# One-core gated cross-attention and mixture of experts: mask fetches and second-norm transposes moved, score banks in pairs, experts inside both branches

## The chip, the cores and the metric

The program runs on one core of a Trainium2 chip. The metric is device time in microseconds (us) of one execution; the profile is of one such execution.

## The reference

```python
x = x + tanh(g_xattn[0]) * xattn(layernorm(x), ctx, mask)       # 8 batches, 256 queries, 512 keys, width 128
    # q, k, v = projections; 16 heads of 8; scores / sqrt(8); masked softmax over keys; times v; output projection
x = x + tanh(g_ffn[0]) * ffn(layernorm(x))
    # probs = softmax(h @ router_w + router_b); top 4 of 16, weights renormalised
    # out = sum over experts of (gelu(h @ w1e + b1e) @ w2e + b2e) * weight_e       # 128 -> 256 -> 128
```

All data is fp32. The masks of these inputs are all ones.

## The kernel before

**Attention.** The kernel writes every engine's instruction stream by hand and ties the streams together with semaphores. A turn is one batch of 256 queries; the eight turns b = 0 to 7 have 32 units each (`UNITS`): 4 groups of 4 heads, and in each group 2 x 4 pieces. In step j of turn b TensorE (PE) does, in this order:

- `scores_t` (L1019) of unit u = 32b + j: the transposed scores of one head, two matmuls of 128x256 into one bank of `st` (three banks, 3 to 5), with minus the maxima already added in `q_shift`. ScalarE (ACT) takes the exponential of that bank into `probs` (L504).
- `scores` (L1004) of unit u + 20 (`LEAD`): the plain scores of one head, one matmul of 128x512 into one bank of `sc` (three banks, 0 to 2). VectorE (DVE) takes their row maximum (`row_max`, L676). After 16 units `minus_max` splits the maxima, PE transposes them (`transpose_max`, L978), and `shift` (L700) makes the `q_shift` that later `scores_t` read.
- in half of the steps `values` (L1033), 8 records of `probs` times `v_one` into bank 6.
- in some steps one small task that passes through bank 7: `transpose_heads` (L944), `transpose_attn` (L950) and `project_o` (L956, j = 15) of batch b-1; `project_k` (L933, j = 17), `transpose_xn` (L924) and `project_q` (L929) of batch b+2; `project_v` (L937, j = 19) of batch b+1; and for the second norm of batch b-1 `transpose_x1` (L963 and L965, j = 25) and `route`, the router's logits (L971, j = 27). `passing` lets each wait until the result of the task before it, by the table `TURN`, has been taken from bank 7.

**Second norm.** After `project_o`, DVE writes `x1` (`residual`, L718) and makes its statistics at j = 16 to 19 (L647 to L658). GpSimd (POOL) runs `ln_x1`: twelve tiny Newton steps (L404 to L410), then the two normalised tiles `xn2` (L415). These are what `transpose_x1` waits for. ACT copies the result out (L522, L523), and POOL splits it in two halves (`h_halves`, L421 and L423). POOL works in order, and in turn b the order is `x_plus_bo(b-1)`, `bias_t(b+1)`, `ln_x(b+2)`, `bias_q(b+2)` (L356), `ln_x1(b-1)`, `h_halves(b-1)`, then one expert's weights (L429, L431).

**Masks.** `bias_q(b+2)` turns the fetched mask bytes `maskq_u8` into bias values. It runs whether or not the mask is used. SyncE (SP) fetches both masks of batch b+2 (`mask_q` L251, `mask_t` L257) behind `queries_to_scratch(b+2)` (L224), which waits for the queries of j = 23 and 24.

**Branch.** At the start the kernel sums all masks. `attention(masked=False)` stands in one branch body and `attention(masked=True)`, with an added mask matmul in front of every score, in a second one behind it. Both bodies end ahead of the code for the rest, and the first is taken with these inputs.

**The tail and the experts.** After the loops PE finishes the last group's `values`, takes batch 7 through heads, projection, second norm and router (`route`, DVE's `router(1)`, `transpose_weights` L988), and meanwhile starts the experts: a unit is `hidden` (L1119 to L1121, six matmuls of 128x512), GELU on ACT (L583), the token weights on DVE (`weigh`, L849), a high half on ACT (L589), a low half on DVE (`lo_half`, L853) or POOL (L468), and `output` (L1132, six matmuls). There are 64 units. The first 16 (`FIRST`) go over four experts and the first or second half of the tokens, so that units 0 to 7 need only batches 0 to 3; from unit 8 on batch 7's result is needed. Router weights go to DRAM and come back broadcast (`cw_first`, semaphores `ld_first`). After unit 8 the steady state is reached, one unit in 12 matmuls.

## Time and profile before

| what | value |
|---|---|
| median of 3 runs | 584.27 us (583.96 to 586.5) |
| the profiled execution | 582.76 us, span 580.6 us, mean granted TensorE clock 0.898 |
| PE busy | 481.0 us (83%) |
| DVE busy | 407.6 us (70%) |
| ACT busy | 324.3 us (56%) |
| POOL busy | 155.4 us (27%) |

The span is from the first to the last instruction. The profiled execution takes 2.2 us more than its span, and 1.5 us less than the median. Matmuls overlap: two records of 0.40 us can start 0.23 us apart, so for PE the distance between starts is what counts. A PE record's end is modelled. PEld is the loading of the stationary operand.

### The profile page before, as it was taken

Reading aid. Unit: us, or ns where it says so; the run is one execution under the profiler, and the core shown is the slowest. Engines: PE = TensorE matmul, PEld = TensorE weight load, DVE = VectorE, ACT = ScalarE, POOL = GpSimd, SP = SyncE. Lnnn points to the kernel's source line nnn. Section 1 sums busy time; section 2 is a strip of 40 time slices with the busy share of each in tenths; the row PEclk is TensorE's granted clock in tenths of the full one; section 3 lists DMA queues with packets and bytes.
Section 4 is the critical chain, followed back from the end, with each engine's and each line's share of the span. In section 5 each row is a group of like instructions: output and inputs, shape, how many; then the busy total and the mean of one; then the engine's idle time right before and its main releaser. Section 6 shows DMA issues by size and latency. Waiting matters only on the chain.

```text
span 580.6 us, 8248 instructions
## 1 busy us (share of the span) xinstructions
PE 481.0 (83%) x2908; PEld 326.8 (56%) x2908; DVE 407.6 (70%) x694; ACT 324.3 (56%) x481; POOL 155.4 (27%) x245
## 2 busy tenths in 40 slices
PE   4497997499299299299479998568999999999996
PEld 2254664266166156156246655346787777777784
DVE  5499686187087178268348775049899999999997
ACT  2335565166166156256346666155677777777773
POOL 7210030510430350250160405055042233224200
PEclk9569899599699689789879998788999999999999
DMA  8791433133132222321402200500412422342211
GB/s 258 195 242 51 119 91 109 28 91 92 45 109 77 61 74 74 99 55 38 117 18 70 60 1 2 151 1 1 149 72 91 160 113 90 115 157 91 90 74 72
DMA packets 34475, 52.40 MB, mean 90 GB/s; under 512 B 9104, under 2 KB 20768, under 8 KB 32704
## 3 DMA queue, kind: packets, MB, share of 16 engines
q1 hardware_dynamic: 33040, 51.04, 28.7%
q10 hardware_dynamic: 1392, 0.80, 0.6%
q8 instruction: 26, 0.43, 0.3%
q14 instruction: 17, 0.14, 0.1%
HBM read 41.20 MB, written 11.40 MB: 91 GB/s over the span
## 4 chain that ended last, share of the span: by engine, by line
PE 67%; DVE 13%; POOL 7%; issue 5%; DMA 3%; ACT 2%; SPq 2%; ACTq 0%; DVEq 0%; POOLq 0%
PE banks L1019 13%; PE banks L1033 12%; PE banks L1132 12%; PE banks L1004 9%; PE banks L1119 4%; PE banks L1120 4%; PE banks L1121 4%; DVE maxes L676 3%; DVE k_pad L853 3%; POOL xn L415 2%; DMA maskq_u<-in_maskq 2%; DVE probs L849 2%; PE banks L944 1%; SPq L224 1%; PE banks L937 1%
## 5 line engine op out<-in xcount | busy, mean ns | idle before, releaser
L676 DVE TENSOR_REDUCE maxes<-banks 128x1 f32<-128x512 f32 x256 | 166.9, 685 | 108.6 <-PE banks L1004 108.5
L504 ACT ACTIVATE probs<-banks 128x512 f32<-128x512 f32 x256 | 143.7, 598 | 80.9 <-PE banks L1019 79.8
L1019 PE MATMUL banks<-q_shift,k_pad 128*128 128x256 f32 x512 | 124.0, 327 | 0.2 <-DVE q_shift L700 0.2
L1019 PEld LDWEIGHTS banks<-q_shift,k_pad 128*128 128x128 f32 x512 | 87.7, 198 | 44.8 <-ACT probs L504 28.8
L1004 PE MATMUL banks<-k_pad,q_stack 128*128 128x512 f32 x256 | 108.1, 435 | 1.9 <-DVE all_kept L801 1.9
L1132 PE MATMUL banks<-k_pad,w_hi 128*128 128x512 f32 x256 | 93.9, 409 | 1.8 <-DVE k_pad L853 1.3
L1033 PE MATMUL banks<-probs,v_one 128*32 128x256 f32 x1024 | 86.9, 410 | 4.9 <-issue 4.9
L849 DVE TENSOR_TENSOR probs<-probs,v_one 128x1024 f32<-128x1024 f32 x64 | 81.3, 1272 | 10.5 <-ACT probs L583 3.3
L853 DVE TENSOR_TENSOR k_pad<-probs,k_pad 128x1024 fp32r<-128x1024 f32 x61 | 86.7, 1421 | 1.4 <-ACT k_pad L589 0.7
L589 ACT ACTIVATE k_pad<-probs 128x1024 fp32r<-128x1024 f32 x64 | 68.0, 1063 | 29.0 <-PE banks L1132 21.9
L583 ACT ACTIVATE probs<-banks,b 128x1024 f32<-128x1024 f32 x64 | 71.5, 1119 | 17.0 <-PE banks L1121 17.0
L1132 PEld LDWEIGHTS banks<-k_pad,w_hi 128*128 128x128 f32 x256 | 49.2, 192 | 17.7 <-DVE k_pad L853 5.5
L963 PE MATMUL banks<-ident,xn 128*128 128x128 f32 x16 | 4.7, 387 | 64.1 <-POOL xn L415 64.1
L1004 PEld LDWEIGHTS banks<-k_pad,q_stack 128*128 128x128 f32 x256 | 52.2, 205 | 7.2 <-DVE maxes L676 4.3
L356 POOL TENSOR_SCALAR maskq<-maskq_u 128x1024 bf16<-128x1024 uint8 x8 | 8.4, 1046 | 176.3 <-DMA maskq_u<-in_maskq 176.3
L1132 PE MATMUL banks<-k_pad,w_lo 128*128 128x512 f32 x128 | 51.6, 403 | 0.0
L1119 PE MATMUL banks<-h_lo,w_hi 128*128 128x512 f32 x128 | 51.5, 403 | 0.0
L1120 PE MATMUL banks<-h_hi,w_lo 128*128 128x512 f32 x128 | 51.0, 398 | 0.0
L1121 PE MATMUL banks<-h_hi,w_hi 128*128 128x512 f32 x128 | 50.9, 397 | 0.0
L429 POOL TENSOR_SCALAR w_hi<-w_raw 128x512 fp32r<-128x512 f32 x16 | 17.8, 1112 | 105.5 <-DMA w_raw<-in_experts 77.7
L1033 PEld LDWEIGHTS banks<-probs,v_one 128*32 128x32 f32 x1024 | 21.0, 111 | 38.2 <-issue 37.1
L522 ACT ACTIVATE xn_t<-banks 128x256 f32<-128x256 f32 x8 | 3.1, 384 | 70.1 <-PE banks L965 70.1
(120 smaller groups left out, 483.3 us busy)
## 6 DMA issues: line engine op xcount, KB each, us to landing
v_one<-expert_weights SPq DMA_DIRECT2D x12, 1024.0 KB, 4.5
k_pad<-k_rows SPq DMA_DIRECT2D x128, 64.0 KB, 1.9
k_rows<-k_hi SPq DMA_DIRECT2D x16, 256.0 KB, 3.1
q_stack<-q_rows SPq DMA_DIRECT2D x32, 128.0 KB, 2.8
w_raw<-in_experts SPq DMA_DIRECT2D x16, 256.0 KB, 4.7
v_one<-expert_weights SPq DMA_DIRECT2D x8, 512.0 KB, 4.9
ctx_t<-in_ctx_t SPq DMA_DIRECT2D x8, 256.0 KB, 2.7
k_rows<-k_lo SPq DMA_DIRECT2D x8, 256.0 KB, 3.0
```

The lines of the kernel that those rows point to most:

```text
L504: act.activation(probs[:, kt:kt + 2, i, :], st[u % 3].rearrange("p (k q) -> p k q", k=2), ACT.Exp, scale=SCALE).then_inc(exp_done, 1)
L583: act.activation(gel[k % 2], hid[k % 2].rearrange("p a c -> p (a c)"), ACT.Gelu, bias=b1[:, e, k % 2:k % 2 + 1]).then_inc(gelu_ok, 1)
L676: dve.tensor_reduce(maxes[:, b % 2, qt, g, i:i + 1], sc[n % 3], AX_X, ALU.max).then_inc(max_done, 1)
L849: dve.tensor_tensor(gw[k % 2], gel[k % 2], weights, ALU.mult).then_inc(gw_ok, 1)
L853: dve.tensor_tensor(g_lo[:, v % 2, :], gw[v % 2], g_hi[:, v % 2, :].bitcast(F32), ALU.subtract).then_inc(g_lo_ok, 1)
L1004: pe.matmul(sc[n % 3], q_stack[:, b % 2, g, qt * P:(qt + 1) * P], k_pad[s][:, i, :], start=not masked, stop=True).then_inc(sc_full, 1)
L1019: last = pe.matmul(st[u % 3][:, s * NQ:(s + 1) * NQ], k_pad[u // 8 % KBUFS][:, i, (kt + s) * P:(kt + s + 1) * P], q_shift[:, u // 16 % 2, ...
L1033: last = pe.matmul(ov[R * i:R * (i + 1), :], v_one[:, b % 2, kt, HG * i + g, :], probs[:, kt, i, :], start=kt == 0, stop=kt == KT - 1)
L1119: pe.matmul(hid[k % 2][:, c, :], w_hi[:, n, w], h_lo[:, h], start=True, stop=False)
L1120: pe.matmul(hid[k % 2][:, c, :], w_lo[:, n, w], h_hi[:, h], start=False, stop=False)
L1121: last = pe.matmul(hid[k % 2][:, c, :], w_hi[:, n, w], h_hi[:, h], start=False, stop=True)
L1132: last = pe.matmul(out, wt[:, n, w], gt[:, k % 2, g], start=False, stop=True, skip_group_check=True)
```

## The change

- SP fetches the masks of batch b+2 at the start of turn b, ahead of the key loads.
- `transpose_x1` and `route` of batch b-2 are done in turn b at j = 1 and 3 (before: batch b-1 at j = 25 and 27), with ACT's copy at j = 1, DVE's `logits_out` at j = 3 and POOL's `h_halves(b-2)` moved with them. Batch 6's are done in turn 7 at j = 26 and 28. POOL's order in a turn becomes `x_plus_bo(b-1)`, `ln_x(b+2)`, `h_halves(b-2)`, `bias_t(b+1)`, `bias_q(b+2)`, weights, `ln_x1(b-1)`. A list `ORDER` takes the place of `TURN`.
- `sc` becomes two pairs of banks (0 and 1, 2 and 3). PE writes two units' scores one after the other in even steps, and DVE takes both maxima in one instruction of 128x1024.
- `st` has two banks (4 and 5) in place of three: `scores_t(u)` waits for the exponential of u-2, before for that of u-3.
- `transpose_max` of j = 29 is at j = 28, and its `shift` at 29 in place of 30.
- The tail and all experts are a function `experts` that stands in both branch bodies. The tail's order is new: unit 0's `hidden` comes first, outputs and GELUs come earlier, `first_weigh(0)` stands ahead of the last `residual`, and POOL makes one low half (unit 3) in place of three.

```diff
@@ sync
             for b in range(B - 1):
+                if b + 2 < B:
+                    mask_q(b + 2)
+                    mask_t(b + 2)
                 pad_keys(G * (b + 1) + 1)
...
                     queries_to_scratch(b + 2)
-                    mask_q(b + 2)
-                    mask_t(b + 2)
                     pad_keys(G * (b + 2))
@@ gpsimd
                 if b:
                     x_plus_bo(b - 1)
+                if b + 2 < B:
+                    ln_x(b + 2)
+                if b >= 2:
+                    h_halves(b - 2)
                 if b + 1 < B:
                     bias_t(b + 1)
                 if b + 2 < B:
-                    ln_x(b + 2)
                     bias_q(b + 2)
+                if 2 <= b < 2 + EARLY_E:
+                    weight_halves(b - 2)
                 if b:
                     ln_x1(b - 1)
-                    h_halves(b - 1)
-                if 2 <= b < 2 + EARLY_E:
-                    weight_halves(b - 2)
@@ banks
-        sc = [banks[:, n, :] for n in (0, 1, 2)]
-        st = [banks[:, n, :] for n in (3, 4, 5)]
+        sc = [banks[:, 0:2, :], banks[:, 2:4, :]]
+        st = [banks[:, n, :] for n in (4, 5)]
@@ row_max
-                dve.wait_ge(sc_full, n + 1)
-                dve.tensor_reduce(maxes[:, b % 2, qt, g, i:i + 1], sc[n % 3], AX_X, ALU.max).then_inc(max_done, 1)
+                dve.wait_ge(sc_full, n // 2 + 1)
+                dve.tensor_reduce(maxes[:, b % 2, qt, g, i:i + 2], sc[n // 2 % 2], AX_X, ALU.max).then_inc(max_done, 1)
@@ scores
-                wait(pe, max_done, n - 2)
+                if n % 2 == 0:
+                    wait(pe, max_done, n // 2 - 1)
@@ scores_t
-                wait(pe, exp_done, u - 2)
+                wait(pe, exp_done, u - 1)
@@ attention, PE
                         scores_t(u, masked)
-                        if u + LEAD < B * UNITS:
+                        if u % 2 == 0 and u + LEAD < B * UNITS:
                             scores(u + LEAD, masked)
+                            scores(u + LEAD + 1, masked)
...
+                        if b >= 2:
+                            if j == 1:
+                                transpose_x1(b - 2, passing("x1_t", b - 2))
+                            if j == 3:
+                                route(b - 2, passing("logits", b - 2))
...
-                            if j == 25:
-                                transpose_x1(b - 1, passing("x1_t", b - 1))
-                            if j == 27:
-                                route(b - 1, passing("logits", b - 1))
@@ end of vector's stream for attention
             normalise(B - 1, 1)
+            first_weigh(0)
             residual(B - 1)
             for step in range(4):
                 x1_statistics(B - 1, step)
-            first_weigh(0)
+            lo_half(0)
             first_weigh(1)
+            first_weigh(2)
+            lo_half(1)
+            first_weigh(3)
             logits_out(B - 1)
-            router(1, lambda: (lo_half(0), first_weigh(2)), lambda: first_weigh(3))
-            first_weigh(POOLS)
+            router(1, lambda: lo_half(2), lambda: first_weigh(4))
@@ end of PE's stream
+                hidden(*unit(0))
+                values(last_n, 2)
+                values(last_n, 3)
+                transpose_heads(B - 1, 0, passing("heads_t0", B - 1))
+                transpose_heads(B - 1, 1, bank_of("heads_t1", B - 1))
+                hidden(*unit(1))
+                transpose_attn(B - 1, passing("attn_t", B - 1))
+                sum_b2(0)
+                project_o(B - 1, bank_of("wo", B - 1))
+                hidden(*unit(2))
+                output(*unit(0))
+                hidden(*unit(3))
+                output(*unit(1))
+                transpose_x1(B - 1, passing("x1_t", B - 1))
+                hidden(*unit(4))
+                route(B - 1, bank_of("logits", B - 1))
...
             with pe.If(kept > 0):
                 attention(masked=False)
+                experts()
             with pe.If(kept < 1):
                 attention(masked=True)
+                experts()
```

**TensorE, where the second norm of one batch is transposed.** The rows are PE's own instructions; `ident,xn` with ln2_done is the normalised half of `transpose_x1`. In the kernel before they stand in turn 2 at j = 24 and 25:

```order
L1019 MATMUL banks<-q_shift,k_pad 128x256 [waits exp_done]
L1019 MATMUL banks<-q_shift,k_pad 128x256
L1004 MATMUL banks<-k_pad,q_stack 128x512 [waits max_done]
L1019 MATMUL banks<-q_shift,k_pad 128x256 [waits exp_done]
L1019 MATMUL banks<-q_shift,k_pad 128x256
L1004 MATMUL banks<-k_pad,q_stack 128x512 [waits max_done]
L963 MATMUL banks<-ident,xn 128x128 [waits ln2_done,qlo_ok]
L963 MATMUL banks<-ident,xn 128x128
L965 MATMUL banks<-ident,x 128x128 x2
L1019 MATMUL banks<-q_shift,k_pad 128x256 [waits exp_done]
```

In the changed kernel the same batch's are in turn 3 at j = 0 and 1:

```order
L1035 MATMUL banks<-q_shift,k_pad 128x256 [waits exp_done,qshift_ok]
L1035 MATMUL banks<-q_shift,k_pad 128x256
L1018 MATMUL banks<-k_pad,q_stack 128x512 [waits max_done]
L1018 MATMUL banks<-k_pad,q_stack 128x512
L1035 MATMUL banks<-q_shift,k_pad 128x256 [waits exp_done]
L1035 MATMUL banks<-q_shift,k_pad 128x256
L975 MATMUL banks<-ident,xn 128x128 [waits ln2_done,qshift_ok]
L975 MATMUL banks<-ident,xn 128x128
L977 MATMUL banks<-ident,x 128x128 x2
L1035 MATMUL banks<-q_shift,k_pad 128x256 [waits exp_done]
```

The transposes moved eight steps back, into the next turn, and the two score matmuls now stand side by side behind one wait for a maximum.

**GpSimd, the middle of a turn.** The rows are POOL's own, of turn 3; `xn<-x_sb` is the first norm (`ln_x`), `maskq` is `bias_q`, `rstd` the first of the Newton steps of `ln_x1`. Before:

```order
L383 TENSOR_TENSOR x_bo<-x_bo,dead 128x256 [waits xbo_step]
L364 TENSOR_SCALAR maskt<-maskt_u 128x1024 [waits maskt_ok,st_full,ld_maskt0]
L395 TENSOR_SCALAR xn<-x_sb,meanvar,rstd 128x128 [waits xnt_full]
L395 TENSOR_SCALAR xn<-x_sb,meanvar,rstd 128x128
L356 TENSOR_SCALAR maskq<-maskq_u 128x1024 [waits maskq_ok,max_done,ld_maskq1]
L404 TENSOR_TENSOR rstd<-rstd 128x2 [waits ln2_y]
```

Now:

```order
L400 TENSOR_TENSOR x_bo<-x_bo,dead 128x256 [waits xbo_step]
L412 TENSOR_SCALAR xn<-x_sb,meanvar,rstd 128x128 [waits xnt_full]
L412 TENSOR_SCALAR xn<-x_sb,meanvar,rstd 128x128
L438 CAST h_hi<-xn_t 128x256 [waits xn2t_ok]
L440 TENSOR_TENSOR h_lo<-xn_t,h_hi 128x256 [waits hhi_ok]
L381 TENSOR_SCALAR maskt<-maskt_u 128x1024 [waits maskt_ok,st_full,ld_maskt0]
L373 TENSOR_SCALAR maskq<-maskq_u 128x1024 [waits maskq_ok,max_done,ld_maskq1]
L446 TENSOR_SCALAR w_hi<-w_raw 128x512 [waits ld_exp1]
L448 TENSOR_TENSOR w_lo<-w_raw,w_hi 128x512 [waits w_hi_ok]
L421 TENSOR_TENSOR rstd<-rstd 128x2 [waits ln2_y]
```

The mask bias still stands ahead of the Newton steps; the split of the batch before last and one expert's weights came in between.

## Rows read from the trace of the kernel before

**Rows 1.** The page, part 2: granted clock of TensorE in 40 slices of 14.5 us.
```profile
PEclk9569899599699689789879998788999999999999
```
**Rows 2.** Waits of the whole run: who waited for whom: us in total, times, longest.
```profile
PE banks L963 <- POOL xn L415: 64.1, 8, 11.9
```
**Rows 3.** Timeline of SP and POOL, turn 2: start, us, engine, line.
```profile
147.03 0.60 SPq L251 DMA_DIRECT2D maskq_u<-in_maskq  x1
149.53 1.05 POOL L356 TENSOR_SCALAR maskq<-maskq_u 128x1024 bf16<-128x1024 uint8 x1 [28.62 <-DMA maskq_u<-in_maskq]
...
154.10 1.59 POOL L415 TENSOR_SCALAR xn<-x,meanvar,rstd 128x128 f32<-128x128 f32 x2
```
**Rows 4.** Timeline of DVE and PE in turn 2, up to and past the stall.
```profile
138.56 0.16 DVE L658 TENSOR_SCALAR rstd<-rstd 128x2 int32<-128x2 int32 x1
144.07 0.39 PE L1004 MATMUL banks<-k_pad,q_stack 128*128 128x512 f32 x1
155.83 0.66 PE L963 MATMUL banks<-ident,xn 128*128 128x128 f32 x2 [11.37 <-POOL xn L415]
158.72 0.51 PE L1019 MATMUL banks<-q_shift,k_pad 128*128 128x256 f32 x2
```
**Rows 5.** The same steps of PE in turn 6.
```profile
327.45 0.41 PE L963 MATMUL banks<-ident,xn 128*128 128x128 f32 x2 [0.37 <-POOL xn L415]
329.05 0.51 PE L1019 MATMUL banks<-q_shift,k_pad 128*128 128x256 f32 x2
```
**Rows 6.** The chain of waits, project_o of turns 1 and 6: start, us, what.
```profile
87.66 0.64 PE banks L956 x4
317.78 0.66 PE banks L956 x4
```
**Rows 7.** Stretches: PE, PEld, DVE, ACT, POOL busy (count), granted clock, DMA share, GB/s.
```profile
303.00:334.00 31.00, 30.63 (x254) 19.39 (x258) 24.31 (x55) 20.37 (x40) 7.50 (x22) 1.00 0.27 69
155.80:159.00 3.20, 3.17 (x17) 1.95 (x18) 0.69 (x1) 1.15 (x3) 1.51 (x3) 0.55 0.00 0
```
**Rows 8.** Groups by line, the maxima: count | busy us, mean ns | idle before, releaser.
```profile
L676 DVE TENSOR_REDUCE maxes<-banks 128x1 f32<-128x512 f32 x256 | 166.9, 685 | 108.6 <-PE banks L1004 108.5
```
**Rows 9.** Timeline of PE and ACT in turn 2: unit j = 20 and its exponential.
```profile
139.23 0.48 PE L1019 MATMUL banks<-q_shift,k_pad 128*128 128x256 f32 x2
140.00 1.08 ACT L504 ACTIVATE probs<-banks 128x512 f32<-128x512 f32 x2
```
**Rows 10.** Timeline: steps without values, then a unit behind values and its exponential.
```profile
122.98 0.40 PE L1004 MATMUL banks<-k_pad,q_stack 128*128 128x512 f32 x1
123.22 0.40 PE L1019 MATMUL banks<-q_shift,k_pad 128*128 128x256 f32 x2
...
124.35 0.50 PE L1019 MATMUL banks<-q_shift,k_pad 128*128 128x256 f32 x2
124.69 0.39 PE L1004 MATMUL banks<-k_pad,q_stack 128*128 128x512 f32 x1
124.89 0.60 ACT L504 ACTIVATE probs<-banks 128x512 f32<-128x512 f32 x1 [0.60 <-PE banks L1019]
```
**Rows 11.** The chain of waits, the tail.
```profile
364.28 1.76 issue
...
366.68 3.08 issue
...
396.47 2.42 DVE rt L758
```
**Rows 12.** Timeline of DVE, POOL and PE in the tail.
```profile
377.71 0.48 DVE L718 SCALAR_TENSOR_TENSOR x<-banks,tgates,x_bo 128x256 f32<-128x256 f32 x1 [1.72 <-PE banks L956]
...
379.44 2.36 DVE L849 TENSOR_TENSOR probs<-probs,v_one 128x1024 f32<-128x1024 f32 x2
379.49 1.23 POOL L404 TENSOR_TENSOR rstd<-rstd 128x2 f32<-128x2 f32 x1 [18.05 <-DVE rstd L658]
412.63 0.50 PE L1119 MATMUL banks<-h_lo,w_hi 128*128 128x512 f32 x1
```

More of the change, by code:

```diff
@@ L841, in _ @@
                     if b == B - 1 and j == 28:
-                        weights_out(0, [banks[:, 0, :], banks[:, 1, :]])
+                        logits_out(b - 1)
+                    if b == B - 1 and j == 30:
+                        weights_out(0, [banks[:, 2, :], banks[:, 7, :]])
             def weigh(v, k, weights):
@@ L899, in taken @@
                         "q": qlo_ok, "x1_t": x1t_ok, "logits": lg_ok}[task], b + 1
-            def exists(task, b):
-                if task == "max_t":
-                    return 1 <= b < HALVES
-                return {"k": 2, "q": 2, "xn_t": 2, "v": 1}.get(task, 0) <= b < B
             def passing(task, b):
-                turn, at = next((n, k) for n in range(B) for k, (name, ahead) in enumerate(TURN)
-                                if name == task and b == (2 * n if task == "max_t" else n) + ahead)
-                for k in range(turn * len(TURN) + at - 1, -1, -1):
-                    name, ahead = TURN[k % len(TURN)]
-                    n = k // len(TURN)
-                    other = (2 * n if name == "max_t" else n) + ahead
-                    if exists(name, other):
-                        pe.wait_ge(*taken(name, other))
-                        break
-                else:
-                    pe.wait_ge(qshift_ok, 1)
+                at = ORDER.index((task, b))
+                pe.wait_ge(*(taken(*ORDER[at - 1]) if at else (qshift_ok, 1)))
                 return bank_of(task, b)
@@ L1000, in scores @@
                     pe.wait_ge(ld_k[s], 64 * (n // 8 // KBUFS + 1))
-                wait(pe, max_done, n - 2)
+                if n % 2 == 0:
+                    wait(pe, max_done, n // 2 - 1)
+                bank = sc[n // 2 % 2][:, n % 2, :]
                 if masked:
-                    pe.matmul(sc[n % 3], ident_b[:, :], maskq[:, b % 2, qt, :], start=True, stop=False)
-                pe.matmul(sc[n % 3], q_stack[:, b % 2, g, qt * P:(qt + 1) * P], k_pad[s][:, i, :],
-                          start=not masked, stop=True).then_inc(sc_full, 1)
+                    pe.matmul(bank, ident_b[:, :], maskq[:, b % 2, qt, :], start=True, stop=False)
+                last = pe.matmul(bank, q_stack[:, b % 2, g, qt * P:(qt + 1) * P], k_pad[s][:, i, :],
+                                 start=not masked, stop=True)
+                if n % 2:
+                    last.then_inc(sc_full, 1)
             def scores_t(u, masked):
@@ L1104, in _ @@
             pe.wait_ge(flag_ok, 1)
-            kept = pe.value_load(all_kept[0:1, 0:1])
-            with pe.If(kept > 0):
-                attention(masked=False)
-            with pe.If(kept < 1):
-                attention(masked=True)
             def hidden(v, k, e):
@@ L1181 @@
+            kept = pe.value_load(all_kept[0:1, 0:1])
+            with pe.If(kept > 0):
+                attention(masked=False)
+                experts()
+            with pe.If(kept < 1):
+                attention(masked=True)
+                experts()
 def kernel(x, ctx_1024, mask_BxSxS2_bf1, g_xattn, g_ffn, L0_xattn_Wq, L0_xattn_bq, L0_xattn_Wk, L0_xattn_bk,
```

156 lines of the change are left out of this document (83 added, 73 removed).

## The prediction
> **What bounds the kernel now.** I began with the granted clock in 40 slices [rows 1], because PE is busy for 83% of the span and a fall of the clock tells where it was not. From the third turn on every third slice or so is low, and the last 170 us, the steady experts, stand at full clock. Then the table of waits: PE stands for 64.1 us at L963, the transposes of the second norm, and what it waits for is POOL's `xn` [rows 2]. Eight waits: one in turn 6 of 0.4 us [rows 5], two in turn 7 and the tail of 5.8 together, and in turns 1 to 5 one each, of 11.4 [rows 4] to 11.9 us [rows 2], 57.9 us in all. Then the timeline of one such turn shows who is late. DVE has its part of the norm ready at 138.72 [rows 4]. POOL begins the Newton steps only behind the mask bias, and that waits for the mask: SP issues the mask behind the queries at 147.03, POOL makes the bias at 149.53 and is through with `xn` at 155.69 [rows 3]. PE has stopped since 144.4 and goes on at 155.83 [rows 4]. All behind it in PE's stream, which neither DVE nor ACT can do without, stands too. In turn 6, where no mask is fetched, the same place costs 0.4 us, and the stretch from 303 to 334 has a clock of 1.00 and PE busy for 30.63 of 31 us [rows 5, 7]. So an undisturbed turn is bound by PE's own stream, with DVE at 24.3 and ACT at 20.4 us of 31 [rows 7].
>
> **1. The stall goes.** Two edits take it away, and either might nearly do alone. With the mask there early, POOL needs 5.1 us from the end of the bias (150.58) to the end of `xn` (155.69) [rows 3], so from 138.72 it is ready at about 143.8, against 144.4 where PE wants it. With the transposes at j = 1 of the next turn there are some eight more steps of slack. What hides POOL's work from now on is a quarter of a turn, about 8 us against 5.1; the split of batch b-2 and one expert's weights now stand ahead of it, but their inputs are there before DVE's statistics are. SP has the masks' two issues, 0.60 us each [rows 3], ahead of the key load, for which it waits at that point anyway. Gain: 57.9 us of waits. After each stall PE's records are slow: the steps from the transposes to the next `scores_t` behind `values` take 2.89 us in turn 2 at a clock of 0.55 [rows 4, 7] and 1.60 us in turn 6 [rows 5]. That is 1.3 us more, five times: 6.5 us. Together **-64.4 us**. As a test: the five intervals between the projections of turns 1 and 6 are 230.1 us, 46.0 each [rows 6]; less 12.9 this gives 33.1 us for a turn. The moved tasks cost PE the same as before.
>
> **2. Two banks for the exponentials.** Nothing of this shows in the trace before, so I walk through it. Behind `values`, an exponential starts 0.54 us after its unit (124.35 to 124.89) and takes 0.60: its bank is free 1.14 us after the unit's start [rows 10]. In a pair of steps without `values` PE does the unit (0.34 us, as here behind `values`), two scores and the next unit (0.24 each, 122.98 to 123.22) [rows 10] and wants the bank back after 1.05. So it waits some 0.15 us and then loads its weights uncovered for 0.1: 0.25. A turn has eight such pairs. In three of them a task at the odd step covers it, in three a short transpose leaves 0.1, two stay at 0.25. Where ACT first does another task the exponential is later, 0.77 us after its unit at j = 20 [rows 9], and likewise at j = 24: 0.4 and 0.3 more. With the maximum in pairs the `shift` at j = 14 stands behind 1.2 us in place of 0.7 and reaches PE 0.3 later. Sum 0.5 + 0.3 + 0.7 + 0.3 = 1.8 us a turn, for turns 0 to 5; 1.0 for the two last, which lack tasks: **+12.8 us**. Ends: 0, if PE's tasks cover all, and 0.60, one whole exponential, at each of 64 pairs: 38 us. I stay near the walk, since all its terms are rows of this trace.
>
> **3. Maxima in pairs.** 256 instructions of 0.685 us become 128 [rows 8]. Two tensor operations of 128x1024 take 2.36 us [rows 12], so 1.18 each is one end, and twice 0.685, nothing saved, the other. I take 1.2: 175 us become 154. PE's 31 us turn covers DVE either way, so this is worth 0 as long as PE binds. The cover would be gone only if a turn of PE came under DVE's 24 us [rows 7]. Four banks for scores against three let PE run a step further ahead; in turn 0, where DVE is held by statistics, PE waits for k_lo, not for a bank: 0.
>
> **4. Turn 7.** Its wait, part of the 5.8 us above, and the slow records behind it mostly stay, since the transposes are only one step later: **-0.7** (0 to -3).
>
> **5. The tail.** From the branch (364.28) to the first matmul of unit 8 (412.63) are 48.4 us [rows 11, 12]. All of batch 7 hangs on the last `values`, and these stand behind two stretches in which PE's queue gets no instructions, 1.76 + 3.08 = 4.8 us [rows 11]. With the experts in the branch body they go. Against that, unit 0 now goes first: six matmuls of 0.24, 1.4 us. `first_weigh(0)` stands ahead of the residual and needs router weights that come back from DRAM; both inputs are there at much the same time, and it holds the residual up by less than its own 1.2 us. The residual was at 377.71, 13.4 us behind the branch [rows 12]; I put it at 9.3, a gain of 4.1. From there to unit 8: DVE has four large operations in a row beside POOL's Newton steps. One that overlapped such an operation took 1.23 us [rows 12] where twelve and `xn` take 5.1 without; I give 3 us back for some three to five of them. The router is rid of two of POOL's low halves, beside which one of its steps took 2.42 us [rows 11]: 3 us. PE has one more output, 1.4 us, done by then. One of the two stretches of slow records goes, 1.3 as in part 1. 4.1 - 3 + 3 + 1.4 + 1.3 = 6.8: **-7 us** (-2, if the Newton steps cost all that the router gains; -12, if they cost nothing). The Trainium skill, SBUF — State Buffer, section Who interferes with whom, says that VectorE and GpSimd contend for a port pair that one of them holds for a whole instruction. By this rule each of the twelve steps could be held for an operation of 1.2 us and the tail would gain about 2 us in place of 7, the sum being 529 (an estimate from that page).
>
> **6. The end.** Behind the last output PE now has to pass the masked body, at a price of 1.8 to 4.8 us by the branch of before [rows 11]. Most of it runs beside the last `x_t` and the output's way to DRAM: **+0.5** (0 to 4.8, if none does).
>
> **Sum.** -64.4 + 12.8 + 0 - 0.7 - 7 + 0.5 = -58.8 us against the profiled execution of 582.76, that is **524 us**. The profiled one is 1.5 us under the median of 584.27, which is small against the bounds.
>
> **Rivals.**
> - **A: the two banks bind.** Each pair waits for a whole exponential: 38 us in place of 12.8, 549 us. For it: ACT works in order, and four of its tasks a turn stand between two exponentials. Against: ACT is busy for 20 of 31 us [rows 7].
> - **B: another wait takes the stall's place.** At j = 1 to 3 PE now waits for ACT's copy and DVE's `shift`, POOL's split waits for that copy with the mask bias behind it. Half the stall left, 29 us: 553 us. Against: each of these is ready steps ahead.
> - **C: slower, by the clock.** If the short waits of term 2 keep the granted clock at its lower level (1.2 in place of 2.4 GHz), PE's work takes 2.89/1.60 = 1.8 times as long [rows 4, 5], some 27 us more per turn of 33. The gain of 59 us is used up when the clock is low in 59/216 = 27% of the eight turns; at half of them it is 524 + 108 = 632 us. Against: the clock is 1.00 from 303 to 334 with waits of a few tenths in it [rows 7]. The Trainium skill, TensorE: Matmul & The Clock Gate, section A second HAM failure mode, describes just this, a clock that swings because PE is idle for moments between groups while PSUM banks rotate.
> - **D: the change doesn't do what it says.** The mask bias still waits for the maxima of its batch (j = 11); were the Newton steps late all the same by as much, and the tail no shorter, it stays at 583.
> - **E: all covered.** No new wait, tail at its best: 582.8 - 64.4 - 1 - 12 = 505 us.
>
> **How the numbers follow.** The forecast 0.76, A 0.10, B 0.04, C 0.03, D 0.01, E 0.06. The forecast's own bounds: 3 in place of 12.8 and -12 in place of -7 give 509; 25, -2 and +4.8 give 546. I take 508 to 541, which holds the forecast's case but its upper edge and a part of A and E. A measurement tells 0.5% (2.9 us) from no change; only C is slower, D is the same: faster 0.96, same 0.01, slower 0.03.
>
> **What would show it.** Right: no wait at the second norm's transposes in turns 1 to 6, a clock near 1.0 from 80 us on, projections 34 to 36 us apart, small waits of `scores_t` for L504's successor, maxima of about 1.2 us, no long issue stretch before the last heads, but one at the end. Wrong: projections over 37 us apart, a clock under 0.9 in a turn, POOL again waiting for a mask while DVE's guess is ready, or a tail as long as before.

## The result

The changed kernel takes 528.71 us (median of 4 runs, 528.28 to 529.03) against 584.33 of the kernel before on the same chip (583.96 to 586.5): ratio 0.904, 95% interval 0.902 to 0.906. The profiled execution is the one of 528.28 us, with a span of 526.2. The forecast was 524, range 508 to 541.

The page of the changed kernel, part 2, the granted clock in 40 slices, now of 13.2 us:

```profile
PEclk9559799999999999999999999789999999999999
```

The low slices from the third turn on [rows 1] are gone. Low are now only the start and one place in the tail. The waits of the whole run (who waited for whom, us, times, longest):

```profile
PEld banks L1035 <- ACT probs L524: 27.5, 75, 0.7
PEld banks L1049 <- ACT probs L524: 5.9, 16, 0.4
PE banks L1149 <- DVE k_pad L878: 8.7, 6, 3.2
```

PE no longer waits for POOL's `xn` in the turns; the 64.1 us of [rows 2] have become one wait of 3.4 us in the tail. The timeline of turn 2 shows why. SP and POOL first, then PE (three dots stand for rows left out):

```profile
113.57 0.43 SPq L267 DMA_DIRECT2D maskq_u<-in_maskq  x1
...
122.75 1.04 POOL L373 TENSOR_SCALAR maskq<-maskq_u 128x1024 bf16<-128x1024 uint8 x1 [7.84 <-issue]
...
132.42 0.20 POOL L421 TENSOR_TENSOR rstd<-rstd 128x2 f32<-128x2 f32 x1 [6.57 <-DVE rstd L679]
...
135.84 1.59 POOL L432 TENSOR_SCALAR xn<-x,meanvar,rstd 128x128 f32<-128x128 f32 x2
```

```profile
127.07 0.71 PE L968 MATMUL banks<-wqkvo,attn_t 128*128 128x128 f32 x4 [0.34 <-DVE q_shift L721]
132.32 1.16 PE L949 MATMUL banks<-wqkvo,ctx_t 128*128 128x128 f32 x8 [0.47 <-DVE k_lo L688]
146.04 0.38 PE L975 MATMUL banks<-ident,xn 128*128 128x128 f32 x2
```

SP issues the mask 13.5 us ahead of the projection of turn 2 (127.07), where before it was 13.4 us behind it [rows 3, with the projection at 133.62]: 27 us sooner. POOL stands ready for DVE's guess, the first value of the Newton steps (it waits 6.57 us for it, where before the guess had lain ready for POOL [rows 3, 4]), is through at 137.4, and PE takes `xn` at 146.04: 8.6 us of slack. Two small waits for DVE are all that PE's matmuls show in this stretch. Busy time and granted clock over most of turn 2 to 3, to be read against [rows 7]:

```profile
143.00:176.00 33.00, 31.96 (x256) 19.27 (x254) 24.45 (x37) 21.30 (x41) 12.66 (x27) 1.00 0.36 99
```

Full clock, and PE busy for 97%. The maxima by line, in place of [rows 8]:

```profile
L697 DVE TENSOR_REDUCE maxes<-banks 128x2 f32<-128x1024 f32 x128 | 155.6, 1222 | 52.2 <-PE banks L1018 50.6
```

The difference of the two profiled executions by stretch of PE's timeline. The projections of turns 1, 6 and 7 (L956 before, L968 now) start at 87.6, 317.7 and 348.5 before and at 92.5, 265.4 and 297.2 now; the last `values` of the loop at 363.57 and 311.65; the last matmul at 576.04 and 520.11.

| stretch | before | now | difference | forecast |
|---|---|---|---|---|
| start to projection of turn 1 | 87.6 | 92.5 | +4.9 | +2.7 |
| five intervals to turn 6 | 230.1 | 172.9 | -57.2 | -55.4 |
| turn 6 to 7 | 30.8 | 31.8 | +1.0 | +1.0 |
| to the loop's last `values` | 15.1 | 14.5 | -0.6 | -0.7 |
| to the last matmul | 212.5 | 208.5 | -4.0 | -7 |
| to the end of the span | 4.6 | 6.1 | +1.5 | +0.5 |

The last column gives each stretch its terms of the forecast, and term 2 by the number of turns in it. The stretches give -54.4 us, as the spans do (580.6 and 526.2), and the profiled executions differ by 582.76 - 528.28 = 54.5. The forecast of -58.8 was met in the turns; it missed at the start, in the tail and at the end.

The tail in rows of DVE, POOL and PE (the transposes of the last batch's second norm, the router, and the place where output 4 of the experts stands):

```profile
320.71 0.48 DVE L739 SCALAR_TENSOR_TENSOR x<-banks,tgates,x_bo 128x256 f32<-128x256 f32 x1 [1.62 <-PE banks L968]
...
322.31 1.22 DVE L878 TENSOR_TENSOR k_pad<-probs,k_pad 128x1024 fp32r<-128x1024 f32 x1
323.45 2.35 DVE L874 TENSOR_TENSOR probs<-probs,v_one 128x1024 f32<-128x1024 f32 x2
...
335.36 0.19 DVE L745 TENSOR_TENSOR logits<-banks,rows 128x32 f32<-128x32 f32 x1 [6.26 <-PE banks L983]
...
340.30 2.46 DVE L779 TENSOR_TENSOR rt<-rt,top 128x128 f32<-128x128 f32 x1
...
346.75 1.28 DVE L796 COPY x_sb<-banks 16x512 f32<-16x512 f32 x2 [0.70 <-PE banks L1000]
347.96 1.20 DVE L874 TENSOR_TENSOR probs<-probs,v_one 128x1024 f32<-128x1024 f32 x1
349.09 1.21 DVE L878 TENSOR_TENSOR k_pad<-probs,k_pad 128x1024 fp32r<-128x1024 f32 x1
```

```profile
322.49 1.10 POOL L421 TENSOR_TENSOR rstd<-rstd 128x2 f32<-128x2 f32 x1 [10.48 <-DVE rstd L679]
323.66 1.06 POOL L423 TENSOR_TENSOR rstd<-rstd 128x2 f32<-128x2 f32 x1
324.81 1.07 POOL L425 TENSOR_SCALAR rstd<-rstd 128x2 f32<-128x2 f32 x1
325.97 1.11 POOL L427 TENSOR_TENSOR rstd<-rstd 128x2 f32<-128x2 f32 x1
327.16 0.19 POOL L421 TENSOR_TENSOR rstd<-rstd 128x2 f32<-128x2 f32 x1
```

```profile
332.13 0.41 PE L975 MATMUL banks<-ident,xn 128*128 128x128 f32 x2 [3.38 <-POOL xn L432]
...
346.11 1.04 PE L1000 MATMUL banks<-ident,rt 128*16 128x128 f32 x8 [0.43 <-DVE rt L790]
350.35 0.69 PE L1149 MATMUL banks<-k_pad,w_hi 128*128 128x512 f32 x1 [3.20 <-DVE k_pad L878]
```

The Newton steps of POOL take 1.1 us while DVE has its operations of 1.2 us, and 0.2 us without; five of the twelve are long. The router's step at 340.30, which takes 0.3 us elsewhere, stands beside the one low half that POOL still makes (340.06, 2.55 us). Behind the weights' transposes (346.11) stands a wait that the forecast didn't have: output 4 waits 3.20 us for its low half, which DVE does only behind the weights' copies and the weighting of unit 5.

### The profile page after: what moved, and what is told of

Its sections match the earlier page's. It is cut to its first block, busy times and chain, and to the rows that moved or that the text cites. A ratio compares the mean times of both kernels' runs of the same rounds, so it can differ in the third digit from the quotient of the medians.

```text
span 526.2 us, 8121 instructions
## 1 busy us (share of the span) xinstructions
PE 476.6 (91%) x2908; PEld 321.9 (61%) x2908; DVE 400.0 (76%) x568; ACT 328.9 (62%) x481; POOL 151.0 (29%) x243
## 4 chain that ended last, share of the span: by engine, by line
PE 73%; DVE 13%; issue 5%; ACT 3%; DMA 2%; POOL 2%; SPq 1%; DVEq 0%; ACTq 0%; POOLq 0%
PE banks L1149 14%; PE banks L1035 14%; PE banks L1049 11%; PE banks L1018 10%; PE banks L1136 5%; PE banks L1137 5%; PE banks L1138 5%; DVE maxes L697 4%; DVE k_pad L878 2%; PE banks L949 2%; PE banks L956 2%; DVE probs L874 1%; ACT probs L524 1%; PE banks L968 1%; DVE q_shift L721 1%
## 5 line engine op out<-in xcount | busy, mean ns | idle before, releaser
L524 ACT ACTIVATE probs<-banks 128x512 f32<-128x512 f32 x256 | 149.4, 598 | 95.5 <-PE banks L1035 90.0
L697 DVE TENSOR_REDUCE maxes<-banks 128x2 f32<-128x1024 f32 x128 | 155.6, 1222 | 52.2 <-PE banks L1018 50.6
L1035 PEld LDWEIGHTS banks<-q_shift,k_pad 128*128 128x128 f32 x512 | 82.5, 192 | 52.3 <-ACT probs L524 27.5
L1018 PE MATMUL banks<-k_pad,q_stack 128*128 128x512 f32 x256 | 87.0, 425 | 3.3 <-DMA q_stack<-q_rows 1.9
L878 DVE TENSOR_TENSOR k_pad<-probs,k_pad 128x1024 fp32r<-128x1024 f32 x63 | 89.3, 1418 | 0.8 <-ACT k_pad L610 0.7
L1049 PE MATMUL banks<-probs,v_one 128*32 128x256 f32 x1024 | 81.8, 392 | 0.0
L1018 PEld LDWEIGHTS banks<-k_pad,q_stack 128*128 128x128 f32 x256 | 42.3, 203 | 8.2 <-DVE maxes L697 4.0
L1049 PEld LDWEIGHTS banks<-probs,v_one 128*32 128x32 f32 x1024 | 20.3, 108 | 31.2 <-issue 15.9
L448 POOL TENSOR_TENSOR w_lo<-w_raw,w_hi 128x512 fp32r<-128x512 f32 x16 | 30.8, 1927 | 1.3
L1136 PEld LDWEIGHTS banks<-h_lo,w_hi 128*128 128x128 f32 x128 | 24.4, 190 | 7.0 <-issue 1.2
L421 POOL TENSOR_TENSOR rstd<-rstd 128x2 f32<-128x2 f32 x24 | 5.6, 231 | 78.2 <-DVE rstd L679 77.0
```

Of the source, the lines that this page charges most:

```text
L524: act.activation(probs[:, kt:kt + 2, i, :], st[u % 2].rearrange("p (k q) -> p k q", k=2), ACT.Exp, scale=SCALE).then_inc(exp_done, 1)
L697: dve.tensor_reduce(maxes[:, b % 2, qt, g, i:i + 2], sc[n // 2 % 2], AX_X, ALU.max).then_inc(max_done, 1)
L878: dve.tensor_tensor(g_lo[:, v % 2, :], gw[v % 2], g_hi[:, v % 2, :].bitcast(F32), ALU.subtract).then_inc(g_lo_ok, 1)
L1018: last = pe.matmul(bank, q_stack[:, b % 2, g, qt * P:(qt + 1) * P], k_pad[s][:, i, :], start=not masked, stop=True)
L1035: last = pe.matmul(st[u % 2][:, s * NQ:(s + 1) * NQ], k_pad[u // 8 % KBUFS][:, i, (kt + s) * P:(kt + s + 1) * P], q_shift[:, u // 16 % 2, ...
L1049: last = pe.matmul(ov[R * i:R * (i + 1), :], v_one[:, b % 2, kt, HG * i + g, :], probs[:, kt, i, :], start=kt == 0, stop=kt == KT - 1)
```

## Experiments

The runs of e1 to e4 share one chip, e5 to e8 another, e9 and e10 a third; the kernel before took 584.79, 586.62 and 585.79 us there. The changed kernel was timed only beside the 584.33 us of the result, so a difference between its median and that of an experiment carries the differences between chips, up to 2.3 us for the kernel before. For small differences the stretches of the profiled executions are given beside the medians, and they decide.

### e1: the early masks alone

```diff
--- before
+++ e1
             for b in range(B - 1):
+                if b + 2 < B:
+                    mask_q(b + 2)
+                    mask_t(b + 2)
                 pad_keys(G * (b + 1) + 1)
...
                     queries_to_scratch(b + 2)
-                    mask_q(b + 2)
-                    mask_t(b + 2)
```

> The kernel before with one edit of the change: SP issues the two mask fetches as the turn begins. Everything else is as before, so the second norm's transposes still stand in the turn of their own batch. Theory of the prediction: POOL has its mask bias done before the statistics come at about 138.7, needs 5.1 us for the Newton steps and xn and is ready at 143.8, before the transposes want it at 144.4; so the stall goes whole or all but a few tenths, 57.9 us of waits and up to 6.5 of slow clock: 518 to 525 us, ratio about 0.89 to 0.90. Rival: the early mask only shortens the stall, because the bias itself waits for the maxima of its batch and POOL's Newton steps are slowed beside DVE; then 2 to 6 us a turn stay, 535 to 555 us, and the move of the transposes to the next turn is what takes the rest.

Measured: 525.15 us, ratio 0.898 (0.896 to 0.901). Two mask issues moved ahead are 59.6 us, more than the whole change with its 55.6. POOL and PE of turn 2:

```profile
131.42 1.58 POOL L416 TENSOR_SCALAR xn<-x,meanvar,rstd 128x128 f32<-128x128 f32 x2
```

```profile
134.39 0.44 PE L964 MATMUL banks<-ident,xn 128*128 128x128 f32 x2 [0.70 <-DVE q_lo L663]
...
139.66 0.44 PE L979 MATMUL banks<-ident,neg_m 128*128 128x128 f32 x2 [0.76 <-DVE logits L725]
```

`xn` is there at 133.0 and PE takes it at 134.39, held up by 0.7 us by DVE and no longer by POOL. So the margin was 0.7 us; it was thin, and enough. But the five intervals of the projections are 34.6 us on average (88.96 to 261.79; the three in the middle are 34.9), not 33.1: with the stall gone, two waits for DVE of 0.7 to 0.8 us a turn come to light. The first theory holds, at the upper edge of its 518 to 525 us, with these two waits as the larger part of what it missed.

### e2: the transposes a turn on, the masks late

The changed kernel with `mask_q` and `mask_t` back behind `queries_to_scratch` (the edit of e1 the other way).

> The changed kernel with the mask fetches back at their old place behind the queries; the transposes stay a turn on. Theory: the transposes at j = 1 stand about 19 us behind the projection, and POOL's xn behind the late mask about 22 to 25 us behind it, so some 3 to 6 us per turn of stall come back in turns 1 to 5 with slow records behind it: 545 to 560 us, PE waiting for POOL's xn or for ACT's copy of it. Rival: putting the transposes off is enough by itself; the late mask is then hidden too and the time is that of the changed kernel, 528 to 530 us.

Measured: 575.34 us, ratio 0.984 (0.982 to 0.986). Both theories missed: putting the transposes off by 8 us gives almost nothing. POOL and PE of turn 2 to 3, where the projection of turn 2 was at 135.56:

```profile
153.58 1.04 POOL L372 TENSOR_SCALAR maskq<-maskq_u 128x1024 bf16<-128x1024 uint8 x1 [31.12 <-DMA maskq_u<-in_maskq]
154.71 0.62 POOL L445 TENSOR_SCALAR w_hi<-w_raw 128x512 fp32r<-128x512 f32 x1
155.41 1.26 POOL L447 TENSOR_TENSOR w_lo<-w_raw,w_hi 128x512 fp32r<-128x512 f32 x1
...
160.04 1.58 POOL L431 TENSOR_SCALAR xn<-x,meanvar,rstd 128x128 f32<-128x128 f32 x2
```

```profile
161.77 0.66 PE L974 MATMUL banks<-ident,xn 128*128 128x128 f32 x2 [7.07 <-POOL xn L431]
```

PE wants `xn` 19.1 us behind the projection where before it was 10.8 [rows 4] behind 133.6, 8.3 later. But POOL is through 26.1 us behind it, where before it was 22.1 [rows 3]: 4.0 later, since the mask bias comes at 18.0 in place of 15.9 and a weight split of 1.9 us now stands between it and the Newton steps. Of the stall of 11.4 us in this turn remain 7.1; over the five turns 57.9 us of waits become 32.3. Yet the five intervals (44.1 us each in place of 46.0) are only 9.6 us shorter, not 25.6. The banks take 5.9 back in them (e3, below). The other 10 us are slow records: behind the stall of 6.71 us in turn 3 to 4 the granted clock is 0.50 from 205 to 213 us, where in the kernel before, behind one of 11.59, it is 0.50 from 201.5 to 206 and 1.00 again from 207. A shorter stall was followed by a longer slow stretch; why is not shown.

### e3 and e4: the banks

e3 is the changed kernel with three single banks each for maxima and exponentials, as before. e4 keeps the two exponential banks of the change and takes single banks for the maxima only.

```diff
--- changed
+++ e3
-        sc = [banks[:, 0:2, :], banks[:, 2:4, :]]
-        st = [banks[:, n, :] for n in (4, 5)]
+        sc = [banks[:, n, :] for n in (0, 1, 2)]
+        st = [banks[:, n, :] for n in (3, 4, 5)]
...
-                wait(pe, exp_done, u - 1)
+                wait(pe, exp_done, u - 2)
```

> The changed kernel with the banks of before: three single ones for the maxima, three for the exponentials; all else as changed. Theory of the prediction: two exponential banks cost 1.8 us a turn in turns 0 to 5 and 1.0 in the two last, 12.8 us, and turn time goes from 34.6 to about 33: 515 to 519 us. Rival 1: the waits at the exponential banks are slack that DVE's and the tasks' waits would take instead; then 526 to 530 us. Rival 2: the single maxima bring DVE up to 24 us of 33 again and waits for maxima appear, time 522 to 526.

> The changed kernel with two banks for the exponentials, but three single ones for the maxima (one bank lies idle). If the cost of the banks is all the exponentials', as in the prediction, the time is that of the changed kernel, 527 to 530 us. If the maxima in pairs have a price or a gain of their own, it shows here: under 525 us, pairing costs (PE waits for a pair of 1.22 us at a time); over 531 us, pairing had helped by keeping DVE free.

Measured: e3 517.34 us, ratio 0.885 (0.884 to 0.887); e4 524.49, ratio 0.896 (0.894 to 0.898). So the banks cost 11.4 us in all, of which 7.2 fall to the exponentials (e4 less e3) and 4.2 to the pairs (changed less e4, whose four runs lie between 523.02 and 527.4). The theory for e3 holds (515 to 519), and of the cases named for e4 the one in which pairing costs. In the profiled executions the projection of batch 7 comes at 308.85 (e3), 317.28 (e4) and 319.96 us (changed). That of e4 is the slowest of its runs and is 0.8 us late already ahead of the first scores, at the projection of the first queries (20.71, where the others have 19.94 and 20.00). Counted from there it is 7.7 us for the exponentials and 3.4 for the pairs, near the medians. The five intervals of the projections are 33.4, 34.2 and 34.6 us on average. Waits of PE's weight loads for an exponential, first in e3, then in e4:

```profile
PEld banks L1031 <- ACT probs L524: 23.5, 57, 0.4
```

```profile
PEld banks L1031 <- ACT probs L524: 33.9, 85, 0.7
```

28 more waits and 10.4 us more. With three banks there are such waits too, and the kernel before has 28.8 us of them; part of a weight load's wait passes beside matmuls, so these sums are not lost time. With pairs the sum is the same (27.5 + 5.9), so what pairs add is not a wait for exponentials. What they add in turn 0 shows at the start: the first `scores_t` comes 16.9 us behind the first queries' projection in the changed kernel and 16.2 behind it in e3 and in e4. There PE waits for maxima four times, the longest time here:

```profile
25.81 2.35 PE L1018 MATMUL banks<-k_pad,q_stack 128*128 128x512 f32 x4 [0.53 <-DVE maxes L697]
```

A pair of maxima takes 1.22 us in one piece, where the first of two single ones frees its bank after 0.68.

### e5: the low half ahead of the weights

```diff
--- changed
+++ e5
-            weights_out(1, acc[2:4])
             dve.wait_ge(g_lo_ok, POOL_UNIT + 1)
-            for v in range(5, len(FIRST)):
+            lo_half(4)
+            weights_out(1, acc[2:4])
+            first_weigh(5)
+            for v in range(6, len(FIRST)):
```

> The changed kernel with one order altered on VectorE in the tail: unit 4's low half stands ahead of the copies of the router's weights and of unit 5's weighting. In the changed kernel output 4 waits 3.20 us for that low half at 350.35 and the records behind it are slow. Theory: this wait is new to the changed kernel and is what ate the missing 3 us of the forecast for the tail; 2.5 to 4 us go, 524.7 to 526.2. Rival: the wait only moves to the next output or to the sum over the second half, since VectorE has the same work in all; then under 1 us, 527.7 to 528.7.

Measured: 526.16 us, 2.5 less than the changed kernel; the spans are 523.5 and 526.2. From the weights' transposes to the sum over the second half it is 7.4 us (346.07 to 353.47) in place of 10.2, and 6.7 before. The wait of 3.20 us is gone with the slow records behind it; a shorter one of 1.62 comes in at the next output, so that the rival is right in a part:

```profile
351.88 0.50 PE L1151 MATMUL banks<-k_pad,w_hi 128*128 128x512 f32 x1 [1.62 <-DVE k_pad L878]
```

The net is 2.8 us in this stretch, and the last matmul comes 2.7 us sooner behind the projection of batch 7 (197.4 in place of 200.2). The first theory holds: the 3 us missing in the tail are this one wait.

### e6: the experts once, behind the branch

> The changed kernel with the experts once, behind both branch bodies, as before; all else as changed. Theory: PE's queue again gets no instructions behind the branch for 1.8 + 3.1 us ahead of the last values, and the jump over the second body at the end goes: +4.8 in the tail, -1.5 at the end, so 531 to 533 us. Rival 1: with unit 0 now first behind the branch, part of the gap is covered by it and by VectorE's other work, +1 to +2: 529 to 531. Rival 2: no difference, 528 to 529: then the gap was never on the path.

Measured: 534.3 us (531.05 to 535.45), 5.6 more than the changed kernel. The chain of waits has the two stretches without instructions again:

```profile
312.56 3.19 issue
...
317.80 1.47 issue
```

With them the projection of batch 7 is at 327.16 in place of 319.96, 7.2 us later, of which 0.3 is there a turn before; everything behind it keeps its distance (the last matmul 200.1 us later in both), and the end is 1.5 shorter. So the experts in both bodies gain 6.9 in the tail, more than the 4.7 of the stretches: the records between them are slow (`values` 1.93 us in place of 1.07). The theory has the mechanism, and its 531 to 533 us lack these records.

### e7: VectorE clear of the Newton steps

One line: DVE waits for POOL's last Newton step ahead of `lo_half(0)`.

> The changed kernel, in which VectorE waits in the tail for GpSimd's last Newton step before it does unit 0's low half. Of the twelve steps in the changed kernel five took 1.06 to 1.14 us beside VectorE's 1.2 us operations and seven about 0.2. Theory: a large VectorE operation holds GpSimd's small one for its own length; with VectorE clear all twelve take 0.19 to 0.23 us, xn ends 4.4 us earlier, at about 327.6 in place of 332.0, and the time changes by little, since VectorE's four operations come some 3.5 us later: -1 to +3 us, 527.5 to 531.5. Rival: the long steps are cold starts or semaphore delays of GpSimd after 10 us of idling; then the first steps stay near 1.1 us although VectorE is clear.

Measured: 528.5 us (528.13 to 529.21), no difference. The timeline of POOL:

```profile
322.59 0.20 POOL L421 TENSOR_TENSOR rstd<-rstd 128x2 f32<-128x2 f32 x1 [10.47 <-DVE rstd L679]
...
325.72 0.20 POOL L427 TENSOR_TENSOR rstd<-rstd 128x2 f32<-128x2 f32 x1
326.02 5.32 POOL L432 TENSOR_SCALAR xn<-x,meanvar,rstd 128x128 f32<-128x128 f32 x2
```

All twelve steps take 0.20 to 0.22 us and end at 325.9 in place of 330.3. What was held was held by DVE's operations, not by a cold start. But the theory forgot the two operations of `xn` behind them. Now DVE's large operations run beside those, and the two take 5.32 us in place of 1.59; `xn` ends at 331.3, 0.6 earlier than in the changed kernel. The holding moved from one place to the next. PE takes `xn` at 332.84 without a wait, 0.7 us later than in the changed kernel with its wait of 3.38, as outputs 0 and 1 ahead of it now come later. So the held steps alone did not set the time.

### e8: the last norm on VectorE

```diff
--- changed
+++ e8
 (POOL)
-            ln_x1(B - 1)
...
 (DVE)
+            last_norm()
             lo_half(0)
             first_weigh(1)
             first_weigh(2)
-            lo_half(1)
-            first_weigh(3)
             logits_out(B - 1)
-            router(1, lambda: lo_half(2), lambda: first_weigh(4))
+            router(1, lambda: lo_half(1), lambda: first_weigh(3))
+            lo_half(2)
+            first_weigh(4)
...
 (PE)
                 hidden(*unit(2))
-                output(*unit(0))
-                hidden(*unit(3))
-                output(*unit(1))
                 transpose_x1(B - 1, passing("x1_t", B - 1))
+                hidden(*unit(3))
...
                 route(B - 1, bank_of("logits", B - 1))
+                output(*unit(0))
```

`last_norm` is POOL's code with its last two operations of a step in one, as DVE's first norm has it.

> The changed kernel with the last batch's Newton steps and xn on VectorE itself (nine small operations of about 0.25 and two of 0.25 in place of GpSimd's 9.7 us), the second norm's transposes and the router logits ahead of outputs 0 and 1 on PE, ScalarE's copies with them, and two more of the low halves and weightings laid into the router. Theory: the tail from the last values to the end is set by the chain residual, norm, transposes, router, so it shortens by the 4.4 us of held steps and more: logits on VectorE at 328 to 330 in place of 335.4, 4 to 9 us less in all, 520 to 525. Rival: the tail is bound by the sum of VectorE's work (eleven operations of 1.2 us and the router), of which nothing goes: 0 to 2 us less, 526.5 to 529.

Measured: 522.92 us (521.03 to 524.25), 5.8 less than the changed kernel. DVE:

```profile
325.32 0.60 DVE L898 TENSOR_SCALAR xn<-x,meanvar,rstd 128x128 f32<-128x128 f32 x2
...
329.25 0.18 DVE L744 TENSOR_TENSOR logits<-banks,rows 128x32 f32<-128x32 f32 x1
...
339.57 3.39 DVE L873 TENSOR_TENSOR probs<-probs,v_one 128x1024 f32<-128x1024 f32 x1
```

`xn` is done 2.4 us behind the guess, the logits are 7.4 us behind the residual (321.83) in place of 14.7. From the projection of batch 7 to the last matmul it is 194.7 us in place of 200.2, 5.5 less. The first theory holds in its time, 520 to 525 us. But the run also alters the order of outputs, transposes and low halves, and what the norm alone is worth was not isolated. The 3.39 us of the last row stand beside POOL's low half of unit 3, and just ahead of them PE's wait for a low half ends, the longest in this tail:

```profile
339.49 0.80 PE L1166 MATMUL banks<-k_pad,w_hi 128*128 128x512 f32 x1 [4.70 <-DVE k_pad L877]
```

### e9 and e10: all parts, and the bodies swapped

e9 has e3's banks and e8's tail, with the low half of unit 3 on DVE. e10 is e9 with `If(kept < 1)` ahead of `If(kept > 0)`.

> The changed kernel with the banks of before (e3, measured at 11.4 us less), the last norm on VectorE with the order of e8 (5.8 us less), and unit 3's low half on VectorE in place of GpSimd, beside which one of VectorE's weightings took 3.39 us in e8. Theory: the three lie in different sections and add up, 11.4 + 5.8 + 1 to 2: 509 to 511.5 us. Rival: VectorE binds the tail, so the low half given to it takes back what e8 won, 512 to 515.

> As e9, with the two branch bodies in the other order: the one for masked batches stands first and is jumped over at the start, the one that runs here is the last. Theory: the 1.5 us that the changed kernel lost at the end, behind the last output, is PE's jump over the second body, and goes; at the start PE fetches its queue anew at the branch whichever body comes (1.7 to 1.9 us of issue there before and after): 1 to 2 us less than e9. Rival: the jump then costs at the start what it cost at the end or more (1.5 to 3 us, as behind the branch of before), same as e9 or up to 2 us more.

Measured: e9 513.03 us (510.62 to 513.47), ratio 0.875 (0.873 to 0.878), better than both kernels. The turns are those of e3 (projection 7 at 309.49 against 308.85), the tail those of e8: 195.7 us to the last matmul, against 194.7. So the banks and e8's tail add up (528.71 - 11.4 - 5.8 is 511.5, and the chip's kernel before is 1.5 us slower), and the low half moved to DVE wins nothing; its 1 to 2 us were not there. The time lies outside the theory's 509 to 511.5 and in the rival's range, 512 to 515.

e10: 514.9 us (514.2 to 515.94), 1.9 more than e9. The start, first e9, then e10:

```profile
22.86 0.14 DVE L817 TENSOR_SCALAR all_kept<-banks 1x1 int32<-1x1 f32 x1
23.95 6.60 PE L1028 MATMUL banks<-k_pad,q_stack 128*128 128x512 f32 x11 [1.91 <-DVE all_kept L817]
```

```profile
22.13 0.14 DVE L817 TENSOR_SCALAR all_kept<-banks 1x1 int32<-1x1 f32 x1
26.77 3.61 PE L1028 MATMUL banks<-k_pad,q_stack 128*128 128x512 f32 x6 [5.47 <-issue]
```

From the flag to the first `scores` it is 4.6 us in place of 1.1. At the end 1.2 us are won (from the last matmul to the end of the span 4.7 in place of 5.9). A jump over a body costs some 3.5 us where all wait for it, and 1.2 to 1.5 at the end, beside the output's way out. The rival holds.

## Why the forecast was near, and where it was off

**Term 1, the stall (-64.4).** Right in place and nearly in size. In e3, which has all edits in the turns but those of the banks, five intervals are 63.1 us shorter than before (46.0 to 33.4); the forecast's 33.1 us for a turn without the stall was 33.4. The step "either might nearly do alone" is half wrong. The masks do it alone (e1). The transposes a turn on alone leave 7.1 of 11.4 us (e2), because the eight steps of slack were counted against POOL's old times, and the change itself puts a weight split between the mask bias and the Newton steps. What the later transposes seem good for was not in the forecast: the two waits for DVE in e1 are not in e3, whose intervals are 1.2 us shorter (34.6 and 33.4). The two runs differ in POOL's order and in `transpose_max` as well, so this share is argued and not isolated.

**Term 2, two exponential banks (+12.8).** Over-sized: 7.2 us by the medians, 7.7 by the profiled executions, 0.8 us a turn in place of 1.8. The premise "nothing of this shows in the trace before" is not right: there, weight loads wait 28.8 us for exponentials in 64 waits. Two banks add 28 waits and 10.4 us to those of e3, more than the time that they cost. Which of the walk's parts (the pairs of steps, ACT's other tasks, the shift) was too large was not isolated.

**Term 3, pairs of maxima (0).** The step "this is worth 0 as long as PE binds" failed: 3.4 to 4.2 us. The operation is as forecast (1.22 us), but latency counts besides busy time. The part in turn 0 is seen in rows (0.7 us up to the first `scores_t`), and 0.4 us a turn in the intervals. Through which wait the latter go was not isolated. Terms 2 and 3 together were put at 12.8 and are 11.4, so that two errors of different sign stand behind a good sum. Up to the projection of turn 1 they cost 3.0 us (92.5 less 89.5 in e3), forecast 2.7. The other 1.9 of the +4.9 there stand in e3 too, and 1.4 in e1, and no term of the forecast has them. The granted clock is lower in these runs than before in two stretches (36 to 50 us: 0.83 and 0.84, before 0.88; 62 to 70 us: 0.84 and 0.85, before 0.93); what lowers it stays open.

**Term 4, turn 7 (-0.7).** Measured -0.6, but with a share of the banks in it. In e3 the stretch is 1.7 us shorter (15.1 to 13.4): of the wait of 1.9 us that was to "mostly stay" 1.1 is left there and none in the changed kernel, and the banks take 1.1 back.

**Term 5, the tail (-7).** Measured -4.0. From the loop's last `values` to the projection of batch 7 it is 13.4 us before (363.57 to 376.96) and 8.3 now: -5.1, forecast -4.1. The forecast's own parts for this, 4.8 less 1.4 for unit 0, give at most 3.4; that the records between the two stretches were slow (e6) is what it lacked. The Newton steps cost 2.7 us (9.5 to 12.2 us from the projection to the transposes), forecast 3; but e7, in which they are not held, has the transposes no sooner, so that it is more than their length that costs here. The router wins 3.5 (17.5 to 14.0 from there to the weights' transposes), forecast 3, and for the reason given: before, three of its steps take 1.52, 2.49 and 2.05 us beside POOL's low halves, now one takes 2.46. One more output done: 1.5 (165.3 to 163.8 from the sum over the second half to the last matmul), forecast 1.4. What failed is the step "one of the two stretches of slow records goes, 1.3", in whose place comes a wait of 3.2 us with slow records of its own: +3.4 from the weights' transposes to the sum over the second half. The forecast did not ask what stands ahead of `lo_half(4)` on DVE once unit 5's weighting and the copies go before it. e5 shows it.

**The rule on the port (529).** A small operation of POOL takes 1.1 us beside one of DVE of 1.2 and 0.2 alone (e7), and the other way round DVE's 1.23 become 3.39 beside POOL's low half (e8). The Trainium skill, SBUF — State Buffer, section Who interferes with whom, has this as a port pair held for a whole instruction; these rows agree. By it each of the twelve steps could be held, and the time would have been 529, what was measured; but only five were held, and it came out at 529 by another way, the wait for `lo_half(4)`.

**Term 6, the end (+0.5).** Measured +1.5. The jump over the masked body is hidden but for 1.2 to 1.5 us (e6, e10). From the last matmul to the end it is 4.9 us in e3 and 6.8 in e4 with the same two bodies, so this price is not sharp.

**The rivals.** A (549) fell: the pairs of steps do not wait for a whole exponential of 0.60 us; the waits are 0.37 us on average, the longest 0.7. B fell: PE's matmuls show no wait at the transposes and the logits of j = 1 to 3. C fell: with 91 waits of some 0.4 us for exponentials the granted clock is 1.00 in every stretch from 77 to 310 us. The Trainium skill, TensorE: Matmul & The Clock Gate, section A second HAM failure mode, tells of a clock that swings through such moments between groups; these rows don't show it. D fell with the result, in which POOL has its mask before DVE's guess is there. E fell with e3, as the banks are not free.

## What to carry to other kernels

Before a stall is moved away from by changing the order of the waiting engine, look at what the late engine itself waits for: here two fetches issued 27 us sooner gave all of it, and the rest of the change cost some 3 us on balance, while a better choice of the rest was worth some 12 us more (e9 against e1). A shorter stall need not bring its share of time, as the clock behind it counts too (e2). An edit that halves an engine's instructions by making them twice as long can have a price even where that engine has time to spare, since whoever waits for the first half now waits for both. When operations are re-ordered on the engine that many wait for, write down for each one that has moved back who needs it next.

## What the runs showed of the hardware

- A reduction of 128x1024 from two PSUM banks takes 1.22 us, two of 128x512 take 1.37: 11% less by the length of the records, not half. DVE's busy time at this line falls by 7% (166.9 to 155.6 us).
- In the tail DVE and POOL hold each other in both directions: 0.20 to 1.1 us for POOL's smallest operation, 1.59 to 5.32 for its two of 128x128 beside four large ones of DVE (e7), and 1.23 to 3.39 for DVE's 128x1024 (e8).
- How long the granted clock stays low behind a stall does not follow the stall's length: 0.50 for 8 us behind one of 6.7 us (e2, from 205), and for 4.5 us behind one of 11.6 (kernel before, from 201.5).
- A branch costs PE 3.2 + 1.5 us without instructions where work waits behind it (e6), and 3.5 more at the start when a long body is jumped over (e10).
